# First pass of an attention stage: the upper scores computed ahead of the lower ones, and masked by their place instead of by a matmul

### What is the reference?

```python
scores = (term1 + term3 + _rel_shift(term2 + term4)) / jnp.sqrt(dk)
attn = jax.nn.softmax(scores, axis=-1)
```

### Which lines change?

In `stage_s` the four `psD` matmuls now come first, and the `psS` matmuls of the two banks after them. The upper scores are taken one key further on: `psD` column t holds the score with key t+1, not key t, and the predicated copy puts it into column t of `psS`. With that shift, "key at least two beyond the query" is the same as "column beyond the query's own", which is what the table `later` already says. So nothing that is copied has to be masked, and the mask matmul with `never` is gone. At c=1 there is no key after the last, so `psD` is 97 wide there, and one matmul of four columns (`outside`, -1e28) fills the last column of each head. At c=0 `psD` is 98 wide, the upper part of `psS` starts one key later and is 97 wide, and the reduction runs over 195 columns. The tables `never` (in bf16) and `beyond` are gone, and with them the cast that made the first.

On DVE the single wait for all three groups of matmuls becomes two: the copy of bank 0 waits for `psD` and the matmuls of bank 0, the copy of bank 1 for those of bank 1.

```diff
-                        wide = TILE + 1 - c
-                        dve.wait_ge(s_ok.sem, s_ok.at(s1, 3 * c + 3))
                         for b in range(2):
                             own = psS[:, b, 0:PAIR].rearrange("p (h t) -> p h t", h=2)
-                            upper = psD[:, 2 * wide * b:2 * wide * (b + 1)].rearrange("p (h t) -> p h t", h=2)
-                            nc.vector.copy_predicated(own[:, :, c * TILE:c * TILE + wide],
-                                                      later[:, 0:wide].unsqueeze(1).broadcast_to([TILE, 2, wide]),
+                            upper = psD[:, 2 * TILE * b:2 * TILE * (b + 1)].rearrange("p (h t) -> p h t", h=2)
+                            dve.wait_ge(s_ok.sem, s_ok.at(s1, 3 * c + b + 2))
+                            nc.vector.copy_predicated(own[:, :, c * TILE:(c + 1) * TILE],
+                                                      later[:].unsqueeze(1).broadcast_to([TILE, 2, TILE]),
                                                       upper).then_inc(chosen.sem, 1)
                         for b in range(2):
-                            own = psS[:, b, 0:PAIR].rearrange("p (h t) -> p h t", h=2)
+                            own = psS[:, b, 0:PAIR].rearrange("p (h t) -> p h t", h=2)[:, :, 0:S - 1 + c]
...
+                    pe.wait_ge(chosen.sem, chosen.at(s, 2) if c else chosen.at(s - 1))
+                    wide = TILE - c
+                    for j in range(4):
+                        h = 4 * q + j
+                        last = nc.tensor.matmul(psD[:, j * TILE:j * TILE + wide], U[u][0:STACK, h][:, mid],
+                                                K[u][0:STACK, h][:, mid.start + 1:mid.start + 1 + wide], start=True, stop=True)
+                    if c == 1:
+                        last = nc.tensor.matmul(psD[:, 0:4 * TILE].rearrange("p (h t) -> p h t", h=4)[:, :, TILE - 1], ident16[:], outside[:],
+                                                start=True, stop=True)
+                    last.then_inc(s_ok.sem, 1)
                     for b in range(2):
                         pe.wait_ge(s_max.sem, s_max.at(s, b + 1) if c else s_max.at(s - 1, b + 3))
...
-                                last = nc.tensor.matmul(out[:, TILE:S], up[:, mid], key[:, second:second + TILE], start=True, stop=True)
+                                last = nc.tensor.matmul(out[:, TILE:S - 1], up[:, mid], key[:, second + 1:second + TILE], start=True, stop=True)
...
-                    wide = TILE + 1 - c
-                    pe.wait_ge(chosen.sem, chosen.at(s, 2) if c else chosen.at(s - 1))
-                    for j in range(4):
-                        h = 4 * q + j
-                        nc.tensor.matmul(psD[:, j * wide:(j + 1) * wide], U[u][0:STACK, h][:, mid],
-                                         K[u][0:STACK, h][:, mid.start:mid.start + wide], start=(j == 0), stop=False)
-                    upper = psD[:, 0:4 * wide].rearrange("p (h t) -> p h t", h=4)
-                    nc.tensor.matmul(upper[:, :, 1:wide], ident16[:], beyond[:, :, 0:wide - 1], start=False, stop=True).then_inc(s_ok.sem, 1)
```

More of the change, by code:

```diff
@@ L538, in attend @@
         ident16 = sb("ident16", [TILE, TILE], BF16)
-        never32, never = (sb(x, [TILE, NEVER_COLUMNS], dt) for x, dt in (("never32", F32), ("never", BF16)))
-        beyond = never[:, 2 * (TILE + 1):2 * (TILE + 1) + TILE].unsqueeze(1).broadcast_to([TILE, 4, TILE])
-        later = sb("later", [TILE, TILE + 1], U32)
+        never32 = sb("never32", [TILE, NEVER_COLUMNS])
+        outside = sb("outside", [TILE, 4], BF16)
+        later = sb("later", [TILE, TILE], U32)
         wo, bo = sb("wo", [128, 2, C]), sb("bo", [TILE, C])
@@ L827, in _ @@
                 nc.vector.tensor_copy(ident16[:], ident[0:TILE, 0:TILE]).then_inc(made, 1)
-                nc.vector.tensor_copy(never[:], never32[:]).then_inc(made, 1)
-                nc.vector.tensor_scalar(later[:], never32[:, 0:TILE + 1], 0.0, None, ALU.is_lt).then_inc(made, 1)
+                nc.vector.memset(outside[:], NEVER).then_inc(made, 1)
+                nc.vector.tensor_scalar(later[:], never32[:, 0:TILE], 0.0, None, ALU.is_lt).then_inc(made, 1)
                 dve.wait_ge(made, 3)
```

### Where does the old version spend its time?

One profiled execution on the slowest core, in us unless ns is written; L12 is line 12 of the kernel. 1 busy time (PEld: TensorE's weight loads), 2 busy tenths in 40 slices (PEclk: granted clock), 3 DMA queues, 4 the chain that ended last, 5 costly groups with the idle time before them and its releaser, 6 DMA issues. The chain is left out here.

```text
span 3903.5 us, 92302 instructions
## 1 busy us (share of the span) xinstructions
PE 3371.7 (86%) x35174; PEld 2573.9 (66%) x35238; DVE 2714.4 (70%) x6150; ACT 1505.6 (39%) x2989; POOL 1657.7 (42%) x2049
## 2 busy tenths in 40 slices
PE   6999996799999999999995501899399999998996
PEld 5888885577777777777772200677267667675765
DVE  5888885577777777777765787455166666665876
ACT  3444442255555555555562300322033333332221
POOL 2555554265665666666660100477400000004776
PEclk9999998599999999999997855899699999998998
DMA  4666664555555554654635400444233333225775
GB/s 137 189 193 194 191 192 146 112 151 137 138 149 132 147 147 125 152 147 125 154 97 163 141 0 3 111 120 126 92 108 105 117 105 107 95 87 143 202 197 143
DMA packets 450401, 519.32 MB, mean 133 GB/s; under 512 B 63917, under 2 KB 419979, under 8 KB 449572
## 3 DMA queue, kind: packets, MB, share of 16 engines
q1 hardware_dynamic: 428552, 474.63, 42.9%
q0 software_dynamic: 21504, 39.94, 3.8%
HBM read 308.37 MB, written 215.94 MB: 134 GB/s over the span
## 5 line engine op out<-in xcount | busy, mean ns | idle before, releaser
L849 DVE TENSOR_REDUCE p_mx<-p_psS 98x2 f32<-98x392 f32 x1024 | 527.6, 556 | 0.0
L843 DVE COPY_PREDICATED p_psS<-p_later,p_psD 98x198 f32<-98x198 uint32 (+1 forms) x1024 | 325.5, 364 | 250.6 <-PE p_psD L926 250.6
L794 ACT ACTIVATE p_after<-p_psF 98x392 f32<-98x392 f32 x512 | 255.0, 498 | 589.5 <-PE p_psF L939 579.8
L797 ACT ACTIVATE p_probs<-p_psE 98x392 f32<-98x392 f32 x1024 | 450.1, 496 | 0.0
L743 POOL TENSOR_SCALAR_AFFINE_SELECT p_after<-p_after 98x392 f32<-98x392 f32 x512 | 275.1, 537 | 358.0 <-ACT p_after L794 348.5
L1284 POOL COPY sb_wt<-sb_gw 112x8 f32 (+1 forms) x28 | 7.2, 257 | 760.5 <-DMA sb_gw<-scratch_gw 760.4
L747 POOL TENSOR_SCALAR_AFFINE_SELECT p_probs<-p_probs 98x392 f32<-98x392 f32 x512 | 275.0, 537 | 112.3 <-ACT p_probs L797 104.4
L1290 POOL DMA_INDIRECT sb_ye<-scratch_ye,sb_idx x224 | 246.1, 1099 | 83.0 <-issue 59.1
L962 PE MATMUL p_psO<-p_probs,p_v 98*32 98x196 f32 x4096 | 279.1, 344 | 1.8 <-POOL p_probs L747 1.7
L1274 POOL DMA_INDIRECT scratch_xe<-sa_xs,sa_idx x224 | 220.0, 982 | 116.9 <-issue 76.8
L419 POOL TENSOR_TENSOR p_rt<-p_rt 128x784 f32<-128x784 f32 x64 | 187.1, 2924 | 122.6 <-DVE p_st L397 122.6
(11 more groups left out here) (287 smaller groups left out, 10439.5 us busy)
## 6 DMA issues: line engine op xcount, KB each, us to landing
scratch_stack<-p_st SPq DMA_DIRECT2D x64, 784.0 KB, 6.0
p_x<-in_x SPq DMA_DIRECT2D x32, 1176.0 KB
p_L<-scratch_stack SPq DMA_DIRECT2D x192, 196.0 KB, 4.3
p_U<-scratch_stack SPq DMA_DIRECT2D x192, 196.0 KB, 4.5
scratch_xe<-p_zero SPq DMA_DIRECT2D x32, 1024.0 KB, 5.5
ex_xin<-scratch_xe SPq DMA_DIRECT2D x64, 512.0 KB, 4.0
scratch_ye<-ex_y SPq DMA_DIRECT2D x64, 512.0 KB, 2.8
scratch_h<-p_h SPq DMA_DIRECT2D x32, 392.0 KB
```

The source lines that it names most:

```text
L794: act.activation(after[c][:].rearrange("p h t -> p (h t)"), psF[:, 0:4 * TILE], ACT.Exp, scale=DK ** -0.5).then_inc(p_ok.sem, 1)
L797: act.activation(probs[c][:, b, :], psE[:, b, 0:PAIR], ACT.Exp, scale=DK ** -0.5).then_inc(p_ok.sem, 1)
L843: nc.vector.copy_predicated(own[:, :, c * TILE:c * TILE + wide], later[:, 0:wide].unsqueeze(1).broadcast_to([TILE, 2, wide]), upper).then_ ...
L849: nc.vector.tensor_reduce(mx[g1][:, c, 4 * q1 + 2 * b:4 * q1 + 2 * b + 2], own, AX.X, ALU.max).then_inc(s_max.sem, 1)
```

### How fast was the old version?

| | |
|---|---|
| median of three runs | 3898.95 us |
| the profiled execution, own time | 3905.26 us |
| its span in the profile | 3903.5 us |
| PE busy | 3371.7 us (86%) |
| PEld busy | 2573.9 us (66%) |
| DVE busy | 2714.4 us (70%) |
| POOL busy | 1657.7 us (42%) |
| ACT busy | 1505.6 us (39%) |
| granted TensorE clock, mean of the span | 0.928 of full speed |

### What did the forecast say?

PE bounds the attention stage, the other 7% being a PE-DVE loop. 2.08 us an image times 61.2 = 127, plus 2.7 and 3 at the start, gives 133 off 3905.3: 3772, median 3766; range 3738 to 3824.

### Did it help?

Faster: a run takes 3.3% less time than it did.

The changed kernel takes 3773.85 us (median of 4 runs, lowest 3771.53) against 3898.54 of the kernel before on the same chip: ratio 0.9673, 95% interval 0.9652 to 0.9694. One of the four runs (4005.56) was disturbed and is left out of the ratio; the median of the other three is 3772.43. Faster was forecast, and the time lies 6 to 8 us above the forecast 3766, inside its range.

What follows compares the result with a forecast made beforehand.

Steps and rivals of the forecast that it cites:

- mask matmul out: On PE, removing the mask matmul saves 0.17 at each of 8 positions, 1.36 us an image.
- short matmul in: On PE at c=1, the added four-column matmul costs 0.05 each, 0.20 us an image; ends 0 and 0.68.
- loop's wait gone: PE's waits for DVE's row maxima, 1.55 us an image, shrink by 0.90.
- columns: 12 columns fewer in each slot of `psD` and `psS`, 48 an image, save 0.02 us an image.
- `psD` ahead of `psS`: Reordering on PE takes `psD` out of the PE-DVE loop, which then closes just in time; its wait goes to about nothing.
- what is late next: DVE's work after the transposes makes its copy 0.5 late twice an image; 0.65 us of wait stays.
- B: Rival: weighted sums wait for POOL's clearing, taking all the gain in waits; 77 us gain, 3822 us; chance 0.16.
- nobody else is moved: Claim that SP, ACT and POOL, keeping the same lists, are unaffected by the reordering; no cost counted.
- The start: Before the first transposes: cold positions at clock 0.50 gain about 2.7 us, an earlier second pass 3 (0 to 6).
- C: Rival: the four-column matmul's single-element writes cost 0.17 each on PE; 29 us less gain, 3795 us; chance 0.06.
- D: Rival: PE's clock stays at 0.50 after the first transposes, making the kernel slower, some 4250 us; chance 0.03.
- E: Rival: DVE's first copy starts only after bank 1, leaving 0.18 in the loop; 29 us less gain, 3795; chance 0.06.

Runs made afterwards that it cites:

- e1: Kernel before with `psD` and its mask matmul moved ahead of `psS` and a DVE wait per bank, mask matmul kept: 3813.53 us, ratio 0.9767.
- e2: Changed kernel with `psD` and the short matmul back behind `psS` and one DVE wait, mask matmul still out: 3840.80 us, ratio 0.9841.
- e3: Changed kernel with the token loads for a pair of images issued half a pair earlier: 3761.89 us, ratio 0.9631.
- e4: Changed kernel, but DVE waits once, for `psD` and both banks, before its first copy: 3783.14 us, ratio 0.9696.
- e6: Changed kernel run once more, unaltered, as a yardstick: 3774.18 us, ratio 0.9663 of the kernel before.
- e8: Kernel before, mask matmul streamed key by key from a table laid out in that order, only its write scattered: 3978.68 us against 3898.62.

### Why was the prediction right?

**The bound** was read rightly. PE and a loop between PE and DVE made the image: e1 takes nothing from PE's work and shortens the image by the loop's wait; e2 takes only work and leaves the wait.

**The terms of the image**, as forecast and by the distances:

| term, us an image | forecast | measured |
|---|---|---|
| mask matmul out | -1.36 | -1.37 |
| short matmul in | +0.20 | +0.13 |
| loop's wait gone | -0.90 | -0.96 |
| columns | -0.02 | not separable |
| wait for the row maxima's DMA | none | +0.16 |
| other rows | none | +0.07 |
| sum | -2.08 | -1.98 |

The measured sum is the difference of the two images; its terms are rounded. The loop's wait: before, `psD` and `psS` stand 5.73 - 4.39 = 1.34 over e1, and 0.11 lies behind the weighted sums, 1.45; e3, which has the loop and hardly the DMA's wait, stands 4.88 - 4.39 = 0.49 over e1. Gone: 0.96. The DMA's wait is after less e3, 5.04 - 4.88. But e3 still has a little of it: at an image's first position `psS` takes 0.61 after, 0.44 in e3, and 0.37 where nothing waits. Taken from there the DMA's wait is 0.24 and what stays of the loop's 0.42, so that 1.03 is gone; the sum is the same. By the sum, 1.98 x 61.2 = 121 us, the 120.7 of the trace.

- *Mask matmul out*: right, 0.17 each, since PE had nothing else to do there.
- *Short matmul*: 0.05 was too much; 0.13 / 4 = 0.03. The estimate came from a load with 98 columns behind it; with four behind it there is less. The 82 ns estimated from the Trainium skill ("TensorE: Matmul & The Clock Gate", LDWEIGHTS) for such a load don't show between these starts.
- *`psD` ahead of `psS`, and what is late next*: right in kind, and the wait that stays was put too high: 0.42 to 0.49 of the forecast 0.65. By the distances 0.10 of it stands at the 4th position and 0.21 at the 7th, each one on from where the transposes of line 994 make DVE late, as forecast and as in the row at 1195.10. Another 0.10 stands at the 6th, one on from where DVE ends the output projection, which the forecast didn't have. The sign that I named for it, about 40 us in the list of waits, didn't come: the list shows 0.3, since the single waits stay under what it marks. In e4 they are longer, and the list has them.
- *The DMA's wait* was missed. The forecast named B, a wait for POOL, as the one that comes next; it is there with 2.0 us in all. The step that failed is "nobody else is moved": SP's list is the same, but an image became shorter while its loads did not, so a landing that had time to spare became late. Before, `psF` followed 5.8 us behind the first issue of line 689 (below, the one that follows 1206.86 in the earlier trace rows; its DMAs had landed at 1210.84), and over 59 images the landing had 0.76 us or more to spare. After, PE would need it 4.9 behind the issue, at every second image the last one lands 5.3 behind (median; before 4.2), and at 24 of 59 images `psF` starts only when it is there. The earlier trace rows show this DMA, and I had used it for the distance of images and at the start, but had not asked when it lands and who needs it when.
- *The start*: cold positions 2.5 (forecast 2.7). The earlier second pass was 2.4 here (forecast 3), but e6, the same kernel, starts it at 726.78 as the earlier trace rows do, so this gain is not shown beyond scatter.

The row of the kernel before that the point on the DMA's wait speaks of:

```profile
1212.64 0.34 PE L939 MATMUL p_psF<-p_U,p_K 98*98 98x98 bf16 x4
```

Against the median the forecast was 6 to 8 us too good: 6 of them in the image (0.10 x 61.2), the rest within the scatter of the start. That it is so little owes something to luck: in the image the short matmul and the loop's wait came out 0.13 better than forecast, and the waits and rows put at nothing 0.23 worse. In the profiled execution the 8 us of scatter behind the attention stage made up for the rest.

**The rivals.** B: its wait exists, 2.0 us. C: the rule is true and too small for four columns (e8). D: the clock rose as before; at the same place, ahead of the first transposes and behind them, by window in the columns given above:

```profile
730.00:740.00 10.00, 10.00 (x109) 7.77 (x108) 6.01 (x18) 4.48 (x11) 3.21 (x6) 0.50 0.01 2
760.00:770.00 10.00, 10.00 (x177) 8.18 (x175) 9.12 (x29) 6.57 (x19) 7.09 (x12) 1.00 0.02 4
```

E: DVE's first copy does not wait for bank 1. Where DVE is free and waits, as here, it starts 0.39 after bank 0's first matmul. Bank 1 begins 0.18 after that matmul, so a copy that waited for it would start at about 0.57:

```profile
1183.18 0.52 PE L926 MATMUL p_psS<-p_K,p_L 96*98 96x196 bf16 x4
...
1183.57 0.64 DVE L842 COPY_PREDICATED p_psS<-p_later,p_psD 98x196 f32<-98x196 uint32 x2 [0.31 <-PE p_psS L926]
```

The forecast had 0.37 from bank 0. e4, which makes E true, costs 0.17 us an image net.

### What carries over to other kernels?

When a change shortens the period of a loop, list every transfer that has to land once in a period, with its landing time and the start of its user, and see which has the least to spare in the new period; the instruction lists need not change for one of them to become late. Two edits to one loop don't add: taking work off the engine that waits gives back as waiting a part of what the other engine still needs (0.29 us an image in e2, 0.42 to 0.49 on top of the swap). With the DMA that became late beside it, 154 us apart were 125 together. And measure a wait by distances of starts before believing that it is gone from the list.

### What was not expected of the hardware?

A matmul that writes 388 single elements 98 apart takes 0.28 us to the next one instead of 0.17, and the matmuls behind it 0.23 instead of 0.18, while runs of 97 elements show no such price. Four DMAs of 6 KB, issued one behind the other, had landed 3.6 us after the first issue when no load stood close ahead of them on the queue, and 5.6 us when the token loads, two of them of 392 KB, had been issued 3 to 5 us ahead; without those, three of the four were back at their quiet time.
